# Layer 3's input turned back to features in the next stage, and x_dst added inside layer 2's message

**Profiler page.** The page is one execution under the profiler, slowest core; times in us unless marked ns, Lnnn a source line. Parts: engine busy times, 40 slices in busy tenths (PEclk is TensorE's granted clock), DMA queues, the critical chain, the costliest instruction groups (busy, mean ns, idle before and its releaser), DMA issues. The chain is left out here.

```text
span 2409.2 us, 24865 instructions
## 1 busy us (share of the span) xinstructions
PE 1300.1 (54%) x5938; PEld 806.8 (33%) x5938; DVE 1533.4 (64%) x3306; ACT 777.8 (32%) x1610; POOL 1397.2 (58%) x1383
## 2 busy tenths in 40 slices
PE   2333333332766758888388677751999355555000
PEld 1332333321444434444155545430444132233000
DVE  3766676667676757777567578767898855555000
ACT  1232222221565645666122355540333011111000
POOL 5777777772777747777000477750000477777776
PEclk9566556556888889999699899985999677777555
DMA  5433433342222223333011244430010111100000
GB/s 180 129 100 101 115 116 90 110 115 70 60 76 68 77 67 102 101 102 97 20 44 50 85 131 129 133 103 19 30 38 34 32 26 26 26 22 19 22 22 20
DMA packets 120838, 174.99 MB, mean 73 GB/s; under 512 B 36432, under 2 KB 42788, under 8 KB 120772
## 3 DMA queue, kind: packets, MB, share of 16 engines
q1 hardware_dynamic: 75268, 130.08, 15.9%
q0 software_dynamic: 43904, 43.81, 9.3%
q10 hardware_dynamic: 1600, 0.33, 0.1%
HBM read 88.59 MB, written 86.74 MB: 73 GB/s over the span
## 5 line engine op out<-in xcount | busy, mean ns | idle before, releaser
L497 POOL DMA_INDIRECT GA<-table,look_i x588 | 596.9, 1015 | 427.0 <-PEq L1600 183.5
L1753 POOL DMA_INDIRECT XS<-table,look_i x196 | 193.4, 986 | 342.3 <-SPq L1748 282.9
L503 PE MATMUL P<-ident,GA 128*128 128x128 f32 x400 | 78.8, 330 | 340.3 <-DMA GB<-in_x,dst_i 271.4
L288 POOL DMA_INDIRECT GA<-in_x,src_i x196 | 202.2, 1031 | 85.3 <-issue 64.3
L288 POOL DMA_INDIRECT GB<-in_x,dst_i x196 | 208.7, 1065 | 59.8 <-issue 59.8
L1759 POOL DMA_INDIRECT out_x<-XS,seg_i x196 | 192.9, 984 | 62.4 <-issue 62.4
L570 ACT ACTIVATE work<-P 128x512 f32<-128x512 f32 x100 | 59.4, 594 | 417.6 <-PE P L536 326.0
L536 PE MATMUL P<-center,work 128*128 128x128 f32 x600 | 110.5, 341 | 130.8 <-DVE work L1809 123.6
L503 PEld LDWEIGHTS P<-ident,GA 128*128 128x128 f32 x400 | 52.7, 166 | 361.4 <-issue 262.6
L646 PE MATMUL P<-center,work 128*128 128x128 f32 x880 | 138.8, 306 | 62.2 <-ACT work L689 32.3
L646 PEld LDWEIGHTS P<-center,work 128*128 128x128 f32 x880 | 120.0, 210 | 126.6 <-issue 61.0
(11 more groups left out here) (365 smaller groups left out, 3447.3 us busy)
## 6 DMA issues: line engine op xcount, KB each, us to landing
table<-work SPq DMA_DIRECT2D x175, 256.0 KB, 2.3
XN<-in_x SPq DMA_DIRECT2D x98, 256.0 KB, 2.8
out_x<-work SPq DMA_DIRECT2D x85, 256.0 KB, 2.4
GA<-table,look_i POOLq DMA_INDIRECT x588
XN<-in_src_pad SPq DMA_DIRECT2D x13, 512.0 KB, 5.4
cols<-in_dst_halo SPq DMA_DIRECT2D x50, 128.5 KB, 4.8
table<-XN SPq DMA_DIRECT2D x1, 6400.0 KB
src_wide<-in_src_pad SPq DMA_DIRECT2D x12, 512.0 KB, 5.1
```

Source lines behind the costliest of these rows:

```text
L288: pool.indirect_dma_start(buf[:, s % 2, j * D:(j + 1) * D], None, a["x"], bass.IndirectOffsetOnAxis(ap=look[:, s * 8 + j:s * 8 + j + 1], a ...
L497: pool.indirect_dma_start(GA[:, par, j * D:(j + 1) * D], None, table_k, bass.IndirectOffsetOnAxis(ap=look[:, s * 8 + j:s * 8 + j + 1], axis=0)
L503: ins = pe.transpose(dst[:, q * 128:(q + 1) * 128], src[:, q * 128:(q + 1) * 128], ident[:, :])
L1753: pool.indirect_dma_start(XS[:, s * HW + j * D:s * HW + (j + 1) * D], None, table[3], bass.IndirectOffsetOnAxis(ap=look_i[:, s * 8 + j:s * ...
```

**Starting point.**

- time, median of 3 runs (lowest, highest): 2402.7 us (2401.75, 2412.96)
- profiled execution, its own time / its span: 2410.96 us / 2409.2 us
- busy TensorE (PE), VectorE (DVE): 1300.1 us (54%), 1533.4 us (64%)
- busy ScalarE (ACT), GpSimd (POOL): 777.8 us (32%), 1397.2 us (58%)
- DMA over the span: 174.99 MB, mean 73 GB/s
- chain that ended last, by engine: POOL 16%, issue 5%

**Task.**

```python
# layer 2 (L1 in the code): softmax over the edges of one dst, so the weights w of a node add up to 1
w = expv / denom[dst]
ez = ex @ W_e2n.T
msg = w[:, None] * (z_src + ez)
return jax.ops.segment_sum(msg, dst, num_segments=N)
...
x = _layernorm(x + _L1_gnn_ref(x, edge_attr_2, src, dst, ...), axis=-1)
x = _layernorm(x + _L2_gnn_ref(x, edge_index, ...), axis=-1)     # layer 3: attention with 4 heads
x = _layernorm(x + _L3_gnn_ref(x, edge_index, ...), axis=-1)     # layer 4: segment_max of an edge MLP
```

**Modification.** In layer 2 the term x_dst is no longer a second product per 128 columns in the norm (`norm_pe_sum`) but one product of `ident` with XD, accumulated into the message ahead of the weighting; the weights of a segment add up to 1, so the sum is the same. In layer 3 the two steps that turn the normalised rows back into features leave stage j's pipeline; stage k's SyncE reloads the rows from the table, last tile first, through six buffers, TensorE transposes them, and VectorE masks each tile into XD just ahead of its pass-back scan.

```diff
@@ -542,9 +542,8 @@
             yield 0
             pe.wait_ge(T("summed"), k)
             for q in range(4):
-                part = norm_bank(par, False)[:, q * 128:(q + 1) * 128]
-                pe.matmul(part, W[par][7][:, q * 128:(q + 1) * 128], center[:, :], start=True, stop=False)
-                ins = pe.matmul(part, XD[:, bass.ds(s * HW + q * 128, 128)], center[:, :], start=False, stop=True)
+                ins = pe.matmul(norm_bank(par, False)[:, q * 128:(q + 1) * 128], W[par][7][:, q * 128:(q + 1) * 128], center[:, :],
+                                start=True, stop=True)
             ins.then_inc(T("centred"), 1)
 
         def back_pe(pe, T, s, par, k):
@@ -1543,6 +1542,7 @@
                 def message(T, s, par, k):
                     yield 0
                     pe.matmul(P[4 * par][:, :], wfc[:, :], at(XS, s), start=True, stop=False)
+                    pe.matmul(P[4 * par][:, :], ident[:, :], at(XD, s), start=False, stop=False)
                     pe.wait_ge(T("eat"), k * 32)
                     pe.wait_ge(T("weights"), k * 32)
                     pe.matmul(P[4 * par + 1][:, :], spread_all, weight_rows[par][0:2 * PARTS, :], start=True, stop=True).then_inc(T("weights_fm"), 1)
@@ -1693,8 +1693,7 @@
                     dve.wait_ge(T("own"), k)
                     dve.wait_ge(T("summed"), k)
                     dve.scalar_tensor_tensor(W[par][4], P[4 * par + 1][:, :], bias2, F, A.add, A.add).then_inc(T("u"), 1)
-                keeping(dve, S5)
-                pipelined(dve, S5, None, message, summed, partial(norm_dve, dve, far=True), partial(back_dve, dve))
+                pipelined(dve, S5, None, message, summed, partial(norm_dve, dve, far=True))
 
             @block.tensor
             def _(pe):
@@ -1705,9 +1704,6 @@
                     base = HEADS * (k - 1)
 
                     def weights(g):
-                        if g == 0 and not (isinstance(k, int) and k < 2):
-
-                            pe.wait_ge(T("kept"), k - 1)
                         pe.matmul(WB(par, g), spread_g(g), weight_rows[par], start=True, stop=True).then_inc(T("weights_fm"), 1)
 
                     yield 0
@@ -1726,7 +1722,11 @@
                                   start=(g == 0), stop=(g == HEADS - 1)).then_inc(T("head_sum"), 1)
                     pe.wait_ge(T("weights_fm"), base + HEADS)
                     pe.sem_inc(T("weights_free"), 1)
-                pipelined(pe, S5, None, message, None, partial(norm_pe, pe, far=True), partial(back_pe, pe))
+
+                def emb(T, s, par, k):
+                    yield 0
+                    pe.wait_ge(T("emb"), k)
+                pipelined(pe, S5, None, message, None, partial(norm_pe, pe, far=True), emb)
 
             @block.scalar
             def _(act):
@@ -1745,7 +1745,16 @@
 
 
         S6 = Sems("k_")
+        ROWS = [XN[:, 0, :], XN[:, 1, :], GA[:, 0, :], GA[:, 1, :], GB[:, 0, :], GB[:, 1, :]]
         with nc.Block() as block:
+            @block.sync
+            def _(sp):
+                for s in range(NS):
+                    slot, turn = s % 6, s // 6
+                    if turn:
+                        sp.wait_ge(S6(f"turned{s % 2}"), (s - 6) // 2 + 1)
+                    sp.dma_start(ROWS[slot], rows_of(table[3], ((NS - 1) - s) * SE)).then_inc(S6(f"row{slot}"), 16)
+
             @block.gpsimd
             def _(pool):
                 for s in range(NS):
@@ -1768,7 +1777,10 @@
                 dve.wait_ge(S6("top_start"), 1)
                 for s in range(NS):
                     r = (NS - 1) - s
+                    dve.wait_ge(S6(f"turned{s % 2}"), s // 2 + 1)
+                    dve.scalar_tensor_tensor(at(XD, r), at(MORE, r), 0.0, P[4 * (s % 2) + 3][:, :], A.is_equal, A.mult).then_inc(S6("kept"), 1)
                     x = at(XD, r)[:, ::-1]
+                    dve.wait_ge(S6("kept"), s + 1)
                     if s:
                         dve.wait_ge(S6("back"), s)
                     dve.tensor_tensor_scan(x, at(MORE, r)[:, ::-1], x, XD[:, (r + 1) * HW:(r + 1) * HW + 1] if s else car[:, :],
@@ -1829,6 +1841,11 @@
                 def emb(T, s, par, k):
                     yield 0
                     pe.wait_ge(T("emb"), k)
+                for s in range(NS):
+                    pe.wait_ge(S6(f"row{s % 6}"), 16 * (s // 6 + 1))
+                    if s > 1:
+                        pe.wait_ge(S6("kept"), s - 1)
+                    transpose4(pe, P[4 * (s % 2) + 3], ROWS[s % 6]).then_inc(S6(f"turned{s % 2}"), 1)
                 pipelined(pe, S6, None, stream, partial(norm_pe, pe), emb, unrolled=True)
 
             @block.scalar
```

**Forecast.** Each touched stage was taken as bounded by something left in place, with GpSimd's 392 indirect transfers setting the end. Terms of 0 to -3 us, plus up to 2 us in stage k, gave 2401 us, range 2392 to 2408.

**After the run.** Run time stayed within half a per cent, up by 0.43%.

| | before | after |
|---|---|---|
| time, median of 12 runs (lowest, highest) | 2405.29 us (2401.75, 2412.99) | 2415.65 us (2409.93, 2433.64) |
| ratio after / before, 95% interval | | 1.0043 (1.0025 to 1.0061) |
| profiled execution, its own time / its span | 2410.96 / 2409.2 us | 2433.64 / 2431.8 us |

The change costs 10.4 us (2415.65 - 2405.29), or 0.43%, above the top of the stated range.

The account below looks back on a forecast made before the run.

Parts of the forecast that it names:

- the 0.5% that the forecast gave its highest chance, 0.74: Whole kernel: time within 0.5% of before, chance 0.74; faster by over 0.5% had 0.16, slower 0.10.
- GpSimd's 392 transfers (196 gathers, then 196 scatters) set the end of stage k: Stage k: GpSimd's 392 indirect transfers, 16% of the span, and their issue time set the end.
- the slack: Stage k: the other engines are done by 2240 us, so a stream some 30 us later still fits.
- the work put into stage k costs nothing because the stream behind it has slack: Stage k: added loads, transposes and 25 x 0.69 us of masking only delay a stream that can wait.
- the gathers might slow by up to 2 us: Stage k: GpSimd's gathers might slow a little, adding up to 2 us.
- VectorE's masking and TensorE's transposes are off stage j's path: Stage j: removing four transposes and 0.69 us of masking, 25 times, leaves the loop from sum to reduce unchanged.
- the feared other end, 17 us less: Stage j: VectorE's total bounds the loop, which tightens by 0.69 us a tile, giving 2385 us.
- The expected 0 to 2 us of gain: Stage j: taking out transposes and masking gains 0 to 2 us, mostly at the drain.
- stage g would move by about 1 us either way, and perhaps gain 1 more at the drain: Stage g: ScalarE's copy waits for the spread product, moving under 0.1 us a tile; perhaps 1 us less at the drain.

**Why the prediction was wrong.**

The time was forecast at 2401 us, as good as unchanged, in a range from 2392 to 2408; it rose by 0.43%, from 2405.29 to 2415.65 us. The rise stays within the 0.5% that the forecast gave its highest chance, 0.74, but by luck: it holds a cost of 13 us that the forecast did not see. The main cause is in stage k: 24 of GpSimd's gathers, which are on the path that sets the end, start every 1.90 us instead of every 1.32 us, because each has to wait for a VectorE pass-back scan to end, and the maskings now stand between the scans. That makes stage k 13 us longer (516.6 to 529.6 us in the profiled executions). With the maskings all done ahead of the scans, and everything else as changed, stage k took 515.0 us and the kernel 0.9990 of the time before.

- **That GpSimd's 392 transfers (196 gathers, then 196 scatters) set the end of stage k** was right, and so was the slack: the stream of the other engines is done by 2280 us, with the scatters running to 2423 us.
- **That the work put into stage k costs nothing because the stream behind it has slack, and that the gathers might slow by up to 2 us** is the step that failed. The slack was that of the wrong engine. The masking works for a stream that can wait, but it spaces out scans that run beside the gathers, and the gathers have no slack. The gathers' term of up to 2 us measured 13. The sign was there in the trace before: 1.32 us from gather to gather beside the scans, 1.26 us elsewhere, with the scans' own step at 1.32 us.
- **How a gather waits** can be read in three traces: a held gather ends 0.76 to 0.77 us after a scan's end, whatever lies between the scans (kernel before: scan until 1900.09 us, gather until 1900.86; changed kernel: 1911.18 and 1911.95; kernel before with a PSUM copy between the scans: 1901.98 and 1902.74). A free gather takes 0.96 us; by the difference, an estimate, about 0.19 us of a held one lie ahead of the hold. The next gather starts 0.30 us after the end of the last, 1.07 us after the scan's end. In the changed kernel the next scan has begun by then, 0.62 us after the last one's end, and holds it in turn: one gather for each scan.
- **Neither the masking nor the reload traffic does it.** With the maskings ahead of the scans the gathers beside them took 0.95 us at 303 GB/s of traffic; with no masking and no reload, a copy from PSUM to PSUM between the scans made the gathers take 1.61 us and stage k 530.0 us.
- **That VectorE's masking and TensorE's transposes are off stage j's path** was right, and the feared other end, 17 us less, did not come: with that part alone the kernel took 0.9998 of the time before. The expected 0 to 2 us of gain was a loss of 3: the stage takes 215.5 us for 212.3, and its steady slots 8.01 or 8.08 us for 7.95. In one slot of the changed kernel the norm's product starts 0.14 us after the sum's end, at 1766.61 us against 1766.47; in the kernel before it was 0.06 us, 1766.51 against 1766.45. TensorE comes from 0.76 us of idle time there and from 0.23 before. The lag is the same in 24 of the 25 slots, which makes 2 of the 3 us; why the start is later was not tried.
- **That stage g would move by about 1 us either way, and perhaps gain 1 more at the drain** was right in its mechanism and small in size: the loop still waits for the copy behind the spread product, and its step in the timeline went from 5.55 to 5.52 us. The stage gained 3.4 us (mean of three executions each, 155.2 to 151.8). About 2 us of it lie behind the last tile's copy, at the drain, the rest in the loop and its first slots.
- **The sum by stage**: -3.4 in g, +2.9 in j, +13 in k make +12.5 us; measured +10.4 us, with an interval of about 6 to 15 us. Stage h and the softmax scatter too widely from execution to execution to be part of this sum.

The Trainium skill describes such a hold. Its page "SBUF — State Buffer", section "Who interferes with whom", says that a VectorE instruction with two SBUF inputs contends with a GpSimd instruction that reads SBUF, and one with at most one SBUF input, outside the two-port modes, does not. The traces agree: the pass-back scan, with its mask (MORE) and the rows (XD) in SBUF, holds the gathers, which read their indices from SBUF; the masking, with the mask in SBUF and the other input in PSUM, leaves them at 0.95 us.

No run changed the second input alone, but the kernel before has a scan of the same length later in stage k, the max scan of the MLP's output, with one input in SBUF and one in PSUM:

```profile
1942.50 1.28 DVE L1791 TENSOR_TENSOR_SCAN work<-work,P 128x512 f32<-128x512 f32 x1 [2.20 <-PE P L1828]
1942.96 0.96 POOL L1753 DMA_INDIRECT XS<-table,look_i  x1 [0.31 <-issue]
```

All 18 gathers that start inside such a scan there take 0.95 or 0.96 us. So it is not the length of a scan that holds a gather. The two scans also differ in element type, direction and arithmetic, so the second SBUF input is the likely reason and not a proven one.

**What to carry to other kernels.**

Before work is called free because its consumer has slack, look at what runs beside it: an engine that sets the end can be held by another engine's instructions, and then the cadence of those counts, not their sum. Where GpSimd issues indirect transfers on the critical path, put the VectorE instructions that hold it back to back, and other VectorE work before or after them rather than between. Here that order took back the 13 us and no more: with it the whole change took 0.9990 of the time before. Compare the start-to-start step of the bounding instruction in stretches with and without the neighbour before pricing a change in that neighbour.

**What the runs showed of the hardware.**

- A GpSimd indirect gather (0.96 us when free) that is held by a VectorE scan of 1.28 us with both inputs in SBUF ends 0.76 to 0.77 us after that scan, and one gather passes for each scan at every scan step seen: 1.02 us a gather at a step of 1.32 us, 1.60 at 1.90, 1.61 at 1.92.
- A scan of the same 1.28 us with one input in SBUF and one in PSUM held none of the 18 gathers that started inside it (0.95 to 0.96 us).
- Reloads through the DMA queues at 303 GB/s and a 96% DMA share, beside maskings with one SBUF input, left the gathers at 0.95 us.
